# First attention: the last scan level goes to TensorE as products, and tiles hold every fourth token

### What does this kernel compute?

```python
def attn_a(x, w_a, w_x, w_out, V, h0):             # V: complex 64x64
    a  = normed(x @ w_a.T)                         # complex, (b, l, 64)
    xc = normed_x(x @ w_x.T)
    u  = einsum('mn,bln->blm', inv(V), roll(xc, h0))
    s  = scan(s[t] = a[t] * s[t-1] + a[t] * u[t])  # over the 2,048 tokens
    h  = einsum('mn,bln->blm', V, s) + xc
    return h.real @ w_out.T

x = x + attn_a(layernorm(x))
x = x + ffn(layernorm(x))       # 16 experts, each takes its top 256 tokens
x = x + attn_b(layernorm(x))    # linear attention, 16 heads
x = x + ffn(layernorm(x))
```

### What was edited?

At level 0 downward VectorE no longer adds into `SS`. For the first two parts it writes four products (coefficient's real part times both rows, imaginary part times both rows) to `PR`, and TensorE multiplies each by its own copy of the output matrix (a negated one, `MB[:, 3]`, is new) and accumulates in PSUM. For the last two parts VectorE combines the products to real and imaginary parts in `PR`. The states themselves enter PSUM apart from that, as soon as their level is done: positions 0 and 2 of four early, 3 after level 2, 1 after level 1. So that a tile holds positions of one kind, tile t now holds every fourth token from t on. Loads and stores of a group thus move rows of 2,048 bytes, and TensorE's transposes write or read with a stride of four.

```diff
         MB = tbf[:, 3600:3600 + 4 * 2 * D].rearrange("p (i b d) -> p i b d", i=4, b=NB)
+        PR = lev[:, :, :].rearrange("p c t -> p (c t)").rearrange("p (c t) -> p c t", c=4)
+        SPLIT_PARTS = 2
...
-                            x[b, k * GW:(k + 1) * GW, :].rearrange("(t p) d -> p t d", p=P)).then_inc(x_in[g], 16)
+                            x[b, k * GW:(k + 1) * GW, :].rearrange("(p t) d -> p t d", p=P)).then_inc(x_in[g], 16)
...
-                    sp.dma_start(xs[...], acc[0][g * GW:(g + 1) * GW, :].rearrange("(t p) w -> p t w", p=P)
+                    sp.dma_start(xs[...], acc[0][g * GW:(g + 1) * GW, :].rearrange("(p t) w -> p t w", p=P)
                                  ).then_inc(x_in[g], 16)
...   (likewise acc1, the stores to acc[0], out and tab)
                 nc.scalar.activation(MB[r, 0, b, :], ps[r, 7, 0:D], ACT.Copy)
+                nc.scalar.activation(MB[r, 3, b, :], ps[r, 7, 0:D], ACT.Copy, scale=-1.0)
...
-                    last = nc.tensor.transpose(ps[:, 7, t * P:(t + 1) * P], tiles(t), ident[:, :])
+                    last = nc.tensor.transpose(ps[:, 7, t::TPG], tiles(t), ident[:, :])
...   (likewise the other transposes; On[:, n % 2, t::TPG] as the weights of the last product)
-                    at = (TPG * m + t) * P + 1
-                    way_out(m, t, 2, XC[:, 0, at:at + P])
+                    way_out(m, t, 2, XC[:, 0, m * GW + 1 + t:(m + 1) * GW + 1:TPG])
...
+            def states_out(t):
+                for m in range(NK):
+                    for i in range(2):
+                        way_out(m, t, i, SS[:, i, m * GW + t:(m + 1) * GW:TPG])
+            states_out(0)
+            states_out(2)
+            pe.wait_ge(s_ready, 1)
+            states_out(3)
+            pe.wait_ge(s_ready, 2)
+            states_out(1)
             for m in range(NK):
-                pe.wait_ge(s_ready, m + 1)
-                for t in range(TPG):
-                    at = (TPG * m + t) * P
-                    for i in range(2):
-                        last = way_out(m, t, i, SS[:, i, at:at + P])
+                pe.wait_ge(s_ready, m + 3)
+                for t in (0, 2):
+                    for c, i in enumerate((0, 1, 1, 3) if m < SPLIT_PARTS else (0, 1)):
+                        last = way_out(m, t, i, PR[:, c, m * GW // 2 + t // 2:(m + 1) * GW // 2:2])
                 last.then_inc(ao_ready, 1)
...
-            for lv in range(TOP - 1, -1, -1):
+            for lv in range(TOP - 1, 0, -1):
...
+            V.did(nc.vector.memset(PR[:, :, 0:1], 0.0))
+            for m in range(NK):
+                c0 = m * GW // 2
+                w = min(GW // 2, LT // 2 - 1 - c0)
+                q = SS[:, :, 1 + 2 * c0::2][:, :, 0:w]
+                cr, ci = (av[:, i:i + 1, 2 * c0 + 2::2][:, :, 0:w] for i in range(2))
+                if m < SPLIT_PARTS:
+                    V.did(tt(PR[:, 0:2, c0 + 1:c0 + 1 + w], cr.to_broadcast([P, 2, w]), q, ALU.mult))
+                    tt(PR[:, 2:4, c0 + 1:c0 + 1 + w], ci.to_broadcast([P, 2, w]), q, ALU.mult).then_inc(s_ready, 1)
+                else:
+                    times(cr, ci, w, q, PR[:, 0:2, c0 + 1:c0 + 1 + w], False, s_ready, m + 3)
```

More of the change, by code:

```diff
@@ L91, in build @@
         waT = sb("waT", [P, 4, INNER])
-        VV = tbf[0:INNER, 4400:4400 + 4 * INNER].rearrange("p (i n) -> p i n", i=4)
+        VV = tbf[0:INNER, 4700:4700 + 4 * INNER].rearrange("p (i n) -> p i n", i=4)
         RT = sb("RT", [P, P])
@@ L120, in build @@
         xrows = xs[:, :, :].rearrange("p (b j) d -> p b j d", b=NB)
-        MB = tbf[:, 3600:3600 + 3 * 2 * D].rearrange("p (i b d) -> p i b d", i=3, b=NB)
+        MB = tbf[:, 3600:3600 + 4 * 2 * D].rearrange("p (i b d) -> p i b d", i=4, b=NB)
+        PR = lev[:, :, :].rearrange("p c t -> p (c t)").rearrange("p (c t) -> p c t", c=4)
         T1 = sq[:, 0:2, :]
@@ L374, in feed @@
                 for g in range(NG):
-                    sp.dma_start((outf if f else acc[0])[g * GW:(g + 1) * GW, :].rearrange("(t p) w -> p t w", p=P),
+                    sp.dma_start((outf if f else acc[0])[g * GW:(g + 1) * GW, :].rearrange("(p t) w -> p t w", p=P),
                                  xs[:, g * TPG:(g + 1) * TPG, :]).then_inc(base_in, 16)
@@ L381, in feed @@
                         sp.wait_ge(tab_normed, (NT - POOL_TILES) * f + 8 * (q + 1) - POOL_TILES)
-                    sp.dma_start(tab[f][q * 1024:(q + 1) * 1024, :].rearrange("(t p) w -> p t w", p=P),
-                                 tb[:, 8 * q:8 * q + 8, :]).then_inc(tab_stored, 16)
+                    sp.dma_start(tab[f][q * 1024:(q + 1) * 1024, :].rearrange("(g p t) w -> p g (t w)", p=P, t=TPG),
+                                 tb[:, 8 * q:8 * q + 8, :].rearrange("p (g t) w -> p g (t w)", t=TPG)).then_inc(tab_stored, 16)
                 if f:
@@ L389, in feed @@
                 for g in range(NG):
-                    sp.dma_start(xs[:, g * TPG:(g + 1) * TPG, :], acc[0][g * GW:(g + 1) * GW, :].rearrange("(t p) w -> p t w", p=P)
+                    sp.dma_start(xs[:, g * TPG:(g + 1) * TPG, :], acc[0][g * GW:(g + 1) * GW, :].rearrange("(p t) w -> p t w", p=P)
                                  ).then_inc(x_in[g], 16)
@@ L393, in feed @@
                 for g in range(NG):
-                    sp.dma_start(acc1[:, g * TPG:(g + 1) * TPG, :], acc[1][g * GW:(g + 1) * GW, :].rearrange("(t p) w -> p t w", p=P)
+                    sp.dma_start(acc1[:, g * TPG:(g + 1) * TPG, :], acc[1][g * GW:(g + 1) * GW, :].rearrange("(p t) w -> p t w", p=P)
                                  ).then_inc(x_in[g], 16)
@@ L901, in transpose_raw @@
                     j = (n if f else BY_QUARTER[n]) * TPG + t
-                    last = nc.tensor.transpose(ps[:, 1 if f else n, t * P:(t + 1) * P], xs[:, j, :], ident[:, :])
+                    last = nc.tensor.transpose(ps[:, 1 if f else n, t::TPG], xs[:, j, :], ident[:, :])
                 last.then_inc(raw_T, 1)
@@ L916, in spread_scale @@
                         pe.wait_ge(r_wide, 2 * f + q // 2 + 1)
-                    last = nc.tensor.transpose(ps[:, 3, q * P:(q + 1) * P], cnt[:, q * P:(q + 1) * P], ident[:, :])
+                    last = nc.tensor.transpose(ps[:, 3, q::TPG], cnt[:, q * P:(q + 1) * P], ident[:, :])
                 last.then_inc(r_spread, 1)
@@ L1057, in feed @@
                 for q in range(TPG):
-                    last = nc.tensor.transpose(by_tile[:, q], L[:, q * P:(q + 1) * P], ident[:, :])
+                    last = nc.tensor.transpose(by_tile[:, q], L[:, q::TPG], ident[:, :])
                 last.then_inc(logit_T, 1)
@@ L1162, in to_xT @@
                 for t in range(TPG):
-                    last = nc.tensor.transpose(ps[:, 5, t * P:(t + 1) * P], stage[:, (m % 2) * TPG + t, :], ident[:, :])
+                    last = nc.tensor.transpose(ps[:, 5, t::TPG], stage[:, (m % 2) * TPG + t, :], ident[:, :])
                 last.then_inc(transposed, 1)
@@ L1240, in project_out @@
                 for t in range(TPG):
-                    last = nc.tensor.matmul(ps[:, 7, t * P:(t + 1) * P], On[:, n % 2, t * P:(t + 1) * P], wou[:, :],
+                    last = nc.tensor.matmul(ps[:, 7, t * P:(t + 1) * P], On[:, n % 2, t::TPG], wou[:, :],
                                             start=False, stop=True, skip_group_check=True)
@@ L1414, in times @@
                     V.did(tt(to[:, 0, :], t1[:, 0, :], t2[:, 1, :], ALU.subtract))
-                    V.step(tt(to[:, 1, :], t1[:, 1, :], t2[:, 0, :], ALU.add))
+                    last = tt(to[:, 1, :], t1[:, 1, :], t2[:, 0, :], ALU.add)
+                    if done is None:
+                        V.step(last)
+                    else:
+                        last.then_inc(done, 1)
+                        dve.wait_ge(done, count)
             for c, (t0, w) in enumerate(U_CHUNKS):
@@ L1442, in _ @@
                 times(A[:, 0:1, d:], A[:, 1:2, d:], w, ends[:, :, 0:w], ends[:, :, d:], True)
-            for lv in range(TOP - 1, -1, -1):
+            for lv in range(TOP - 1, 0, -1):
                 s, n = 1 << lv, (LT >> (lv + 1)) - 1
[L1445 to L1448, removed]
+                A = lev[:, :, lv_at[lv]:lv_at[lv] + 2 * (n + 1)]
+                for c0 in range(0, n, GW):
+                    w = min(GW, n - c0)
                     q = SS[:, :, 2 * s - 1 + c0 * 2 * s::2 * s][:, :, 0:w]
@@ L1451, in _ @@
                     times(A[:, 0:1, 2 * c0 + 2::2][:, :, 0:w], A[:, 1:2, 2 * c0 + 2::2][:, :, 0:w], w, q, o, True,
-                          s_ready if lv == 0 else None, c0 // part + 1)
+                          s_ready if lv <= 2 else None, 3 - lv)
+            V.did(nc.vector.memset(PR[:, :, 0:1], 0.0))
[7 more added lines that the diff above has]
+                    tt(PR[:, 2:4, c0 + 1:c0 + 1 + w], ci.to_broadcast([P, 2, w]), q, ALU.mult).then_inc(s_ready, 1)
+                else:
+                    times(cr, ci, w, q, PR[:, 0:2, c0 + 1:c0 + 1 + w], False, s_ready, m + 3)
             for n in range(2 * NK):
```

### What did one profiled run look like?

One profiled execution on the slowest core, in us unless ns is written; L12 is line 12 of the kernel. 1 busy time (PEld: TensorE's weight loads), 2 busy tenths in 40 slices (PEclk: granted clock), 3 DMA queues, 4 the chain that ended last, 5 costly groups with the idle time before them and its releaser, 6 DMA issues.

```text
span 656.5 us, 8282 instructions
## 1 busy us (share of the span) xinstructions
PE 389.8 (59%) x2262; PEld 276.4 (42%) x2262; DVE 468.5 (71%) x1506; ACT 224.2 (34%) x544; POOL 356.8 (54%) x387
## 2 busy tenths in 40 slices
PE   4888758027332398668016887988843229776640
PEld 4554424025111297567002454554521118765630
DVE  6687999997887744446289999999688885434340
ACT  2576200005663142223016344535267313322210
POOL 7027891001310478788454798898741026888753
PEclk9998787659655588899658698889965558989885
DMA  6790000005104123334754566675160502333321
GB/s 155 292 363 4 0 0 1 0 0 146 48 16 145 35 59 47 45 46 36 153 129 128 132 161 170 173 187 151 24 192 0 160 16 55 46 45 47 44 23 17
DMA packets 57291, 57.32 MB, mean 87 GB/s; under 512 B 6432, under 2 KB 44960, under 8 KB 55968
## 3 DMA queue, kind: packets, MB, share of 16 engines
q1 hardware_dynamic: 42528, 46.26, 24.5%
q0 software_dynamic: 12288, 9.45, 10.5%
q10 hardware_dynamic: 2432, 1.11, 0.6%
HBM read 38.98 MB, written 17.83 MB: 87 GB/s over the span
## 4 chain that ended last, share of the span: by engine, by line
DVE 31%; POOL 19%; PE 18%; issue 15%; DMA 9%; ACT 3%; DVEq 1%; SPq 1%; ACTq 1%; POOLq 0%
DVE arena L1284 13%; POOL acc L548 6%; DMA out<-arena,idx 6%; POOL out L548 5%; POOL arena L535 4%; DVE arena L1289 3%; DVE tk L1289 3%; DMA acc<-arena,idx 3%; PE ps L973 3%; POOL tb L609 2%; DVE arena L1728 2%; PE ps L1076 2%; DVE bst L1296 1%; PE ps L1237 1%; PE ps L1205 1%
## 5 line engine op out<-in xcount | busy, mean ns | idle before, releaser
L535 POOL DMA_INDIRECT arena<-tab,idx x64 | 63.0, 985 | 68.5 <-DVE idx L1288 49.6
L774 ACT ACTIVATE arena<-ps,b 128x256 f32<-128x256 f32 x128 | 50.2, 476 | 134.6 <-PE ps L1142 134.6
L1284 DVE TENSOR_TENSOR arena<-ps,arena 128x256 f32<-128x256 f32 (+1 forms) x74 | 30.8, 425 | 89.9 <-DMA acc<-arena,idx 34.9
L1142 PE MATMUL ps<-arena,f1w 128*128 128x256 f32 x256 | 71.7, 430 | 17.3 <-DVE arena L1288 11.6
L609 POOL TENSOR_TENSOR tb<-arena 128x512 f32<-128x512 f32 x64 | 70.9, 1127 | 17.1 <-PE ps L1205 13.3
L1152 PEld LDWEIGHTS ps<-f2w,arena 128*128 128x128 f32 x512 | 64.7, 198 | 4.3 <-issue 2.0
L1152 PE MATMUL ps<-f2w,arena 128*128 128x128 f32 x512 | 64.6, 281 | 1.9 <-DVE arena L1289 1.9
L1142 PEld LDWEIGHTS ps<-arena,f1w 128*128 128x128 f32 x256 | 52.4, 215 | 27.3 <-DVE arena L1288 12.4
L548 POOL DMA_INDIRECT out<-arena,idx x32 | 51.1, 1596 | 22.6 <-DMA out<-arena,idx 12.4
L1284 DVE TENSOR_TENSOR arena<-arena 128x256 f32<-128x256 f32 (+22 forms) x109 | 56.8, 555 | 2.2
L548 POOL DMA_INDIRECT acc<-arena,idx x32 | 50.6, 1581 | 9.8 <-issue 8.2
(11 more groups left out here) (291 smaller groups left out, 1013.0 us busy)
## 6 DMA issues: line engine op xcount, KB each, us to landing
arena<-vd SPq DMA_DIRECT2D x62, 256.0 KB, 4.8
tab<-tb SPq DMA_DIRECT2D x8, 640.0 KB, 6.5
f1w<-in_f1T SPq DMA_DIRECT2D x4, 1024.0 KB, 12.2
f2w<-in_f2T SPq DMA_DIRECT2D x4, 1024.0 KB, 14.2
acc<-tb SPq DMA_DIRECT2D x8, 256.0 KB, 19.0
arena<-in_f2b SPq DMA_DIRECT2D x2, 1024.0 KB, 5.9
acc<-xs SPq DMA_DIRECT2D x8, 256.0 KB, 6.5
xs<-acc SPq DMA_DIRECT2D x8, 256.0 KB, 5.6
```

What stands on the lines that cost most here:

```text
L535: pool.indirect_dma_start(out=XE[:, e % RX, h, :], out_offset=None, in_=tab[f], in_offset=bass.IndirectOffsetOnAxis(ap=idx[:, i:i + 1], ax ...
L774: last = nc.scalar.activation(hT[:, e % 2, t, :], ps[:, 2 * (e % 2) + t // 2, (t % 2) * CAP:(t % 2 + 1) * CAP], ACT.Gelu, bias=b1[:, e, t: ...
L1142: last = nc.tensor.matmul(ps[:, 2 * (e % 2) + t // 2, (t % 2) * CAP:(t % 2 + 1) * CAP], f1w[:, e, t * P:(t + 1) * P], xeT[:, e % 2, :], st ...
L1284: return nc.vector.tensor_tensor(o, a, b, op)
```

### How long did it take before?

| what | value |
|---|---|
| time before, median of three | 656.43 us |
| the profiled execution's own time | 658.47 us |
| its span in the trace | 656.5 us |
| VectorE busy | 468.5 us (71%) |
| TensorE busy | 389.8 us (59%) |
| GpSimd busy | 356.8 us (54%) |
| granted TensorE clock, mean | 0.782 |
| DMA rate, slice of the span from 32.8 to 49.2 us (expert weights are loading) | 363 GB/s |
| down scan at levels 2, 1, 0 in the chain of waits | 129.18 to 151.85 us |
| reload of the accumulators | 319.25 to 332.5 us (issues) |

### What did the forecast say?

VectorE was taken to set the pace at the scan's end, and the last scatter to bound the reload. Gains of 4.2 us (scan), 3.5 us (reload) and 0.3 us (first load) sum to 8.0 us: 648.4 us, between 644.5 and 653.0 us.

### Faster or slower?

New time over old: 0.9955, so close to no change.

The changed kernel takes 654.62 us (median of 20 runs, 651.1 to 657.7) against 657.51 us for the kernel before in the same comparison; the ratio is 0.9955, with a 95% interval of 0.9936 to 0.9973. That is 2.9 us less, where 8.0 us had been forecast, and above the forecast range.

What follows compares the result with a forecast made beforehand.

Steps and rivals of the forecast that it cites:

- the reload: Behind the first expert block: rows four times as long shorten issue and transfer of the accumulator loads; 3.5 us less.
- The scan's last level: End of the down scan, where VectorE sets the pace: about 6.9 us against 11.4 us, 4.5 us less, counted as 4.2.
- the first 32 records at half clock: TensorE behind level 1: even so, banks come about as fast as the statistics use them, 0.8 us a group.
- the forecast's 323 to 327.3 us: At the reload: last scatter issued at 319.68 us lands about 3.3 us later, at 323; load behind it by about 327.3.
- Strides of four on TensorE: Second attention and routing: transposes and output products twice as long, over 8 us, ending near 661 us; slower kernel 0.04.
- the first load: The first x load, at the kernel's start, brings perhaps 0.3 us.

### Why was the prediction wrong?

**The main cause.** The kernel became 0.45% faster and not 1.2% because the new layout, from which 3.8 of the 8.0 us were to come, gained 1.55 us instead of 3.5 us at the reload of the accumulators behind the first expert block and was followed by a loss of 1.9 us in the second attention. With the layout alone, and the scan as before, the kernel took 660.26 us against 657.97 us, a ratio of 1.0028 (1.0003 to 1.0052). The largest missing part is the reload, and its cause is shown: the load on its path waits for a scatter that lands 6.0 us after its issue and not 3.3 us. With the loads issued in another order, and nothing else, the kernel took 650.27 us, a ratio of 0.9900, and with that order and contiguous weights in the second attention 649.85 us, which is 8.1 us below the kernel before. Next come the second attention, for which nothing had been counted and whose loss is explained only in part, and the scan, 0.9 us short of its 4.2 us.

**The scan's last level, 4.5 us forecast, 4.2 us counted, 3.3 us measured: right in kind, and short by a microsecond.** From the end of level 1 to the end of the statistics it took 17.74 us before, 14.46 us after (3.3 us less) and 13.3 to 13.9 us in the four other profiles with this scan (3.9 to 4.5 us less). The prediction said that even with the first 32 records at half clock the banks would come as fast as the statistics use them. TensorE came out of 3.33 us without work and was granted a clock of 0.50 for 6.4 us, which at the 0.12 us a record of that stretch is an estimated 54 records; VectorE, done with its products at 146.54 us, waited until 147.77 us for the first bank. In the four other profiles the low clock lasted 3.3 to 5.2 us.

**The reload, 3.5 us forecast, 1.55 us measured: this step failed.** The prediction let the second accumulator's load follow the last scatter, which is right, and took 3.3 us for that scatter's landing, which is wrong. 3.3 us is the median of the 32 scatters; this one has eight loads, 2 MB, under way 0.4 us ahead of it. In the changed kernel it landed 6.0 us after its issue, and in the kernel before after 5.6 us, so the trace before the change had the number. There the wait was hidden behind the issue of the eight loads, which ended at the same time. Issue became faster (3.82 us for eight issues instead of 6.07 us), but the load that waits started 6.45 us behind the first issue instead of 6.14 us; what was gained is its own time, 3.55 us instead of 5.42 us (the forecast's 323 to 327.3 us allow it 4.3 us). With only one load ahead of it the scatter landed in 3.3 us, and the reload took 6.49 us from its first issue to the first addition, against 10.03 us in the changed kernel and 11.58 us before. The two profiles with that order have 6.5 us, the four with the new layout and all eight loads first 9.9 to 10.6 us. The whole kernel fell by 4.35 us, in four executions of which one took 655.66 us; what made it more than these 3.5 us is not shown. The Trainium skill, "DMA: Bandwidth & Descriptors", section "Queues, rings and completion order", says that each DMA engine goes round its queues a packet at a time; a scatter that shares the engines with 2 MB of loads and lands 2.7 us later agrees with that, though no run here separates the engines from the memory behind them.

**Strides of four on TensorE, named as the strongest way to a slower kernel and left out of the sum: this step failed too.** The prediction named strides in weights and in PSUM targets as what could make transposes and output products twice as long, and gave a slower kernel a chance of 0.04. As weights they cost where the clock is full: with the layout alone, 75 records of the way out took 8.07 us at a clock of 1.00, 108 ns each, where contiguous ones took 64 ns (32 in 2.06 us). There the way out became the limit behind the scan, 128 records in 15.2 us, and that stretch grew from 17.74 to 20.45 us. Loads of the second attention's last product took 307 to 337 ns at the stride; contiguous ones took 186 to 338 ns, with a median of 192 ns in the kernel before and of 333 ns in the changed kernel with contiguous weights, where the mean clock of the second attention was lower (0.79 against 0.82). At a clock of 0.50 the way out's records come nearly as slowly either way: 34 in 4.06 us strided, 36 in 3.99 us contiguous. As PSUM targets the strides cost nothing that shows: the transposes behind the scan have a median of 273 ns, and 32 of their records take 3.71 us, before and after. The Trainium skill, "Advanced Engine Details and Errata", section "SBUF Cachelines", says that accesses which each go to a new 16-byte line pay a penalty; four-byte elements at a stride of four do that, and the way out at full clock agrees. The Trainium skill, on the same page, section "PSUM Cachelines", says that any non-contiguous pattern in PSUM slows matmuls significantly; the transposes do not show it, and the measurement decides.

**The second attention: +1.9 us, of which the forecast had nothing.** The last stretch, where nothing overlaps the strided product, grew from 27.83 to 29.89 us. At a mean clock of 0.94 that stretch took 27.83 us with contiguous weights (28.22 us with a slower multiplication besides, see below) and 29.03 us with strided ones, so about 1 us is the stride; at 0.89 it took 30.40 us with contiguous and 29.86 to 30.70 us with strided ones, so the clock costs as much or more. How much of it the stride costs in the whole kernel stays open. Reading the weights contiguously in the changed kernel gave 655.09 us, no gain, and striding them in the kernel before gave a ratio of 1.0047; but in both VectorE's multiplication went from 0.67 to 1.05 us in each of eight groups, an estimated 3 us. With the reload in its other order, the second attention took 148.00 us with that slower multiplication and 148.07 us with the plain one: from the first of the eight to the sixth it took 74.41 us against 72.15 us, as the price asks, but the first came 3.3 us earlier, for a reason that is not shown. The layout alone, with the same instructions in this stretch as the changed kernel, had 151.22 us.

**The rest.** The stretch up to the end of level 1 became 0.5 us shorter in the profiled execution, where 0.3 us were forecast for the first load, and about 2 us shorter in the five other profiles with the new layout. 1.4 us of this difference is one projection at a lower clock (3.3 us for eight matmul records, elsewhere 1.94 us), which the profiles of the old layout and that of the whole change have and the others do not. Two small losses, 0.7 us between the statistics and the reload and 0.8 us in the second expert block, were not tested. The first is within what single profiles of the new layout differ by there (159.4 to 161.8 us); the second stands in all six (180.1 to 181.2 us, against 179.3 and 179.5 us with the old layout), and its cause is open. The executions of the changed kernel spread over 6.6 us, so single profiles do not settle differences of a microsecond.

### What carries over to other kernels?

A wait on the path is priced by the very transfer on the path, under what is in flight with it, and not by the median of its kind: here the trace of the kernel before already had 5.6 us for it where the median was 3.3 us. When a step in front of a wait is shortened, look what else ends at the same moment, and issue ahead of it only what is needed first. A layout that is chosen for one stage is paid in every stage that reads it: price its strides on each engine, as TensorE weights and in VectorE's operands, as terms of the sum. When a stride is moved from one engine to another to test it, look at what the other engine now pays.

### What did the runs show of the hardware?

- A scatter of 128 rows, issued 0.4 us behind the start of 2 MB of loads, landed after 6.0 us with rows of 2,048 bytes in the loads and after 5.6 us with rows of 512 bytes; with 256 KB ahead of it after 3.3 us.
- Weight loads of 128 columns of fp32 took 307 to 337 ns at a stride of four elements, and contiguously 186 to 338 ns. At a clock of 1.00 the way out took 108 ns a record with that stride and 64 ns contiguously; at 0.50 it took 119 and 111 ns. As PSUM targets of transposes the same stride cost nothing that shows (273 ns).
- A VectorE multiplication of 128x512 fp32 elements took 0.67 us contiguously and 1.05 us with either both sources or the destination at a stride of four.
- Coming out of 3.2 to 3.3 us without work, TensorE ran at a granted clock of 0.50 for 3.3 to 6.4 us in the five profiles with this scan, and at 1.00 behind it. The 128 records behind level 1 took 9.66 us where that stretch was shortest and 10.85 us where it was longest.
